# A norm moved into the stage before it, first scores split in halves, and two output biases added to X once

## The edit

Four places are edited.

1. First stage: matmuls ahead of the loads; the first tile of rows is turned, copied and used before the other seven; the rough pass of batch 0 works in halves of two banks each, its row maxima taken from each half and joined; the addition of the first bias to X is moved behind `write_max`.
2. `norm_stage` is gone. `RowsNorm` does the same arithmetic inside `wide_heads_stage`, for tiles 0 to 6 and then for tile 7, with `keep_busy` matmuls around the last pair.
3. The bias of the second cross-attention and that of the second small heads are loaded on all partitions and added to X by one VectorE instruction each.
4. Semaphore counts follow.

```diff
 # l0_stage
-        recip = sb("recip", [P, H])
+        recip, half_mx = sb("recip", [P, H]), sb("half_mx", [P, 4, 2])
...
+            def first_rough(pe, i):
+                r, half = divmod(i, 2)
+                if i == 0:
+                    pe.wait_ge(ctxT_high, 2)
+                    pe.wait_ge(u_high, 1)
+                if i >= 2:
+                    pe.wait_ge(rough_used, i - 1)
+                for c in range(2 * half, 2 * half + 2):
+                    lo = c * BANK if c < 3 else 3 * BANK - 1
+                    n = min(BANK, CTX - lo)
+                    ins = nc.tensor.matmul(ps[:, MAXB + c, 0:n], Uh[0:DC, 0, r * P:(r + 1) * P],
+                                           cTh[0:DC, 0, lo:lo + n], start=True, stop=True)
+                ins.then_inc(rough_ready, 1)
...
                 pe.sem_inc(probs_used, REUSE)
+                pe.wait_ge(buffers_set, 3)
+                for _ in range(8):
+                    nc.tensor.matmul(ps[:, SB, 0:256], m.ones[0:1, 0:P], m.ones[0:1, 0:256], start=True, stop=True)
                 pe.wait_ge(x_loaded, 32)
                 fold_queries(pe)
-                turn_rows(pe)
+                turn_rows(pe, range(0, 1))
                 first_u(pe)
-                for r in range(4):
-                    rough(pe, 0, 0, r)
-                    second_u(pe, 2 * r)
-                    second_u(pe, 2 * r + 1)
+                turn_rows(pe, range(1, PAIRS))
+                for i in range(8):
+                    first_rough(pe, i)
+                    if i >= 1:
+                        second_u(pe, i - 1)
+                second_u(pe, 7)
                 fold_values(pe)
                 turn_max(pe, 0, 0)
...
+                copy_rows(0, 0, 1)
                 for n in range(2):
                     scale_u(act, n)
+                copy_rows(1, 1, 4)
+                copy_rows(2, 4, 8)
...
-                split_T_high(dve, 0, 0)
+                    if t == 0:
+                        split_T_high(dve, 0, 0)
                 dve.wait_ge(u_copied, 2)
                 split_u_high(dve, 0, 0)
-                for r in range(4):
-                    take_max(dve, 0, 0, r)
-                    if r == 2:
-
-                        dve.wait_ge(vo_loaded, 48)
-                        V.tensor_tensor(m.X[:], m.X[:], m.bo0[:].unsqueeze(1).broadcast_to([P, PAIRS, D]), ALU.add
-                                        ).then_inc(x_steps, 1)
+                for i in range(8):
+                    dve.wait_ge(rough_ready, i + 1)
+                    r, half = divmod(i, 2)
+                    V.tensor_reduce(half_mx[:, r, half:half + 1],
+                                    ps[:, MAXB + 2 * half:MAXB + 2 * half + 2, :].rearrange("p c n -> p (c n)")[
+                                        :, 0:(2 * BANK, CTX + 1 - 2 * BANK)[half]],
+                                    axis=AX.X, op=ALU.max).then_inc(rough_used, 1)
+                dve.wait_ge(rough_used, 8)
+                V.tensor_tensor(mx[:, 0, :], half_mx[:, :, 0], half_mx[:, :, 1], ALU.max).then_inc(rough_used, 1)
                 write_max(dve, 0, 0)
                 split_u_high(dve, 1, 1)
                 split_T_high(dve, 1, 1)
+                dve.wait_ge(vo_loaded, 48)
+                V.tensor_tensor(m.X[:], m.X[:], m.bo0[:].unsqueeze(1).broadcast_to([P, PAIRS, D]), ALU.add
+                                ).then_inc(x_steps, 1)
 # small_heads_stage
-                    nc.tensor.matmul(ps[:, 7, P:2 * P], oT[:], wo[:], start=True, stop=bo is None
-                                     ).then_inc(y_ready.sem, 1)
-                    if bo is not None:
-                        nc.tensor.matmul(ps[:, 7, P:2 * P], m.ones[0:1, 0:P], bo[:], start=False, stop=True
-                                         ).then_inc(y_ready.sem, 1)
+                    nc.tensor.matmul(ps[:, 7, P:2 * P], oT[:], wo[:], start=True, stop=True).then_inc(y_ready.sem, 1)
...
                     add_bias(0, 2)
                     front(0)
+                    V.tensor_tensor(m.X[:], m.X[:], bo[:].unsqueeze(1).broadcast_to([P, PAIRS, D]), ALU.add
+                                    ).then_inc(x_updated.sem, 1)
                     add_bias(1, 6)
                     front(1)
+class RowsNorm:
+    SPLIT = 7
+    GROUPS = ((0, 4), (4, 7), (7, 8))
...
+    def sums(self, dve, part):
+        V, (lo, hi), first = self.nc.vector, self.tiles(part), 4 * part
+        ve, mean, var = self.ve[:, lo:hi], self.mv[:, lo:hi, 0], self.mv[:, lo:hi, 1]
+        self.steps.wait(dve, first + 1)
+        for t in range(lo, hi):
+            ins = V.bn_aggr(self.mv[:, t, :], self.st6[:, t, :])
+        ins.then_inc(self.steps.sem, 1)
...
+    def root(self, pool, part):
+        lo, hi = self.tiles(part)
+        self.stats_ready.wait(pool, part + 1)
+        self.nc.gpsimd.tensor_tensor(self.rstd[:, lo:hi], self.ve[:, lo:hi], self.m.nhalf[:, 0:hi - lo], ALU.pow
+                                     ).then_inc(self.rstd_ready.sem, 1)
+
+    def rows(self, dve, part):
+        lo, hi = self.tiles(part)
+        self.rstd_ready.wait(dve, part + 1)
+        for t in range(lo, hi):
+            self.nc.vector.scalar_tensor_tensor(out=self.out[:, t, :], in0=self.src[:, t, :], scalar=self.rstd[:, t:t + 1],
+                                                in1=self.gain[:], op0=ALU.mult, op1=ALU.mult
+                                                ).then_inc(self.rows_ready.sem, 1)
...
 # wide_heads_stage, PE behind the loop over pairs
+                sm.less_ready.wait(pe, 2 * PAIRS)
+                keep_busy(nc, m, 5, 11)
                 turn_probs(PAIRS - 1)
+                keep_busy(nc, m, 5, 4)
                 values_product(PAIRS - 1)
+                norm.turn(pe, 0, 2)
+                norm.turn(pe, 1, 3)
+                keep_busy(nc, m, 5, 2)
                 output(PAIRS - 1)
+                keep_busy(nc, m, 5, 10)
+                norm.copied.wait(pe, 1)
+                norm.turn(pe, 2, 2)
+                keep_busy(nc, m, 5, 6)
...
 # ... and VectorE (ScalarE copies the three groups of turned rows, GpSimd has root(0) behind the last divide)
+                    if t == PAIRS - 1:
+                        dve.wait_ge(ao_ready, PAIRS - 2)
+                        norm.stats(dve, 0, PAIRS - 2)
...
                 attn_out(PAIRS - 2)
+                dve.wait_ge(ao_ready, PAIRS - 1)
+                norm.stats(dve, PAIRS - 2, PAIRS - 1)
+                norm.sums(dve, 0)
+                norm.rows(dve, 0)
                 attn_out(PAIRS - 1)
+                dve.wait_ge(ao_ready, PAIRS)
+                norm.stats(dve, PAIRS - 1, PAIRS)
+                norm.sums(dve, 1)
+                norm.rows(dve, 1)
 # l1_stage
-                nc.tensor.matmul(ps[:, OB, 0:D], attnT[:], m.wo1[:], start=True, stop=False)
-                nc.tensor.matmul(ps[:, OB, 0:D], m.ones[0:1, 0:P], m.bo1[:], start=False, stop=True
-                                 ).then_inc(y_made.sem, 1)
+                nc.tensor.matmul(ps[:, OB, 0:D], attnT[:], m.wo1[:], start=True, stop=True).then_inc(y_made.sem, 1)
...
+                rows_normed.wait(dve, PAIRS)
+                chain.mark(V.tensor_tensor(m.X[:], m.X[:], m.bo1[:].unsqueeze(1).broadcast_to([P, PAIRS, D]), ALU.add))
                 chain.mark(V.tensor_scalar(floor[:], m.ctx_ve[:], 64 * EPS_RMS ** 2, None, ALU.mult))
 # build
-            norm_stage(nc, m, "n3", m.AO, m.Y, m.xT, "rms", 1e-5, gain=m.gain2)
```

More of the change, by code:

```diff
@@ L77, in keep_busy @@
         nc.tensor.matmul(m.ps[:, bank, :], m.ident_bf[:], m.causal_bf[:], start=True, stop=True)
[L80 to L179, removed]
@@ L304, in _ @@
                     reload_nat(b, 2 + b)
-                rows_turned.wait(sp, 2)
+                rows_turned.wait(sp, 3)
                 for dst, src in m.loads[m.n_first_loads:]:
@@ L330, in fold_values, with turn_rows @@
                 ins.then_inc(nv_made, 1)
-            def turn_rows(pe):
-                for t in range(PAIRS):
+            def turn_rows(pe, tiles):
+                for t in tiles:
                     rows_normed.wait(pe, t + 1)
                     ins = nc.tensor.transpose(ps[:, OB + t // 4, (t % 4) * P:(t % 4 + 1) * P], m.Y[:, t, :], m.ident[:])
-                    if t % 4 == 3:
+                    if t in (0, 3, 7):
                         ins.then_inc(rows_turned.sem, 1)
@@ L351, in second_u @@
                 pe.wait_ge(u_copied, h + 1 if h >= 2 else h + 1)
+                if h == 0:
+                    xT_ready.wait(pe, 2)
                 if h == 2:
-                    xT_ready.wait(pe, 2)
+                    xT_ready.wait(pe, 3)
                 bank = SB + h % 2
@@ L368, in rough @@
                     pe.wait_ge(u_high, j + 1)
-                if not (isinstance(j, int) and j == 0 and r == 0):
-                    pe.wait_ge(rough_used, 4 * j + r)
-                if r == 0 and not (isinstance(j, int) and j == 0):
+                pe.wait_ge(rough_used, 4 * j + r + 5)
+                if r == 0:
```

(97 more changed lines are left out.)

## What the kernel has to compute

```python
def _layernorm(x, axis=-1, eps=1e-05):
    m = jnp.mean(x, axis=axis, keepdims=True)
    v = jnp.var(x, axis=axis, keepdims=True)
    return (x - m) / jnp.sqrt(v + eps)

# first cross-attention (8 heads of 64)
sim = jnp.einsum('bihd,bjhd->bhij', q, k) * SCALE
attn = jax.nn.softmax(sim, axis=-1)
...
return out @ Wo + bo

# wide heads, then the norm ahead of the experts
attn_out = ctx @ o_w + o_b + xn
an = _rmsnorm(attn_out, gamma2)            # x / sqrt(mean(x * x) + EPS) * gamma
shared = jax.nn.gelu(an @ sh_w1 + sh_b1, approximate=False) @ sh_w2 + sh_b2
logits = an @ router_w + router_b
...
return shared + routed + an + attn_out

# second cross-attention
return out @ Wo.T + bo
```

## The kernel as it stood

| | before |
|---|---|
| median of 3 runs | 1135.83 us |
| lowest, highest | 1131.84, 1137.1 us |
| the profiled execution: its time | 1133.46 us |
| the profiled execution: its span | 1131.7 us |
| granted TensorE clock, mean (1 is full) | 0.979 |
| PE, PEld busy in the span | 1069.7 us (95%), 842.4 us (74%) |
| DVE, ACT, POOL busy | 781.2 us (69%), 567.8 us (50%), 599.7 us (53%) |

### Profiler output for the unedited kernel

How to read it: one execution, slowest core, us unless ns; L and a number is a source line. 1 busy time by engine, 2 the same in 40 slices (tenths; PEclk the granted TensorE clock), 3 DMA queues, 4 the chain that set the end, 5 groups by cost and what they waited for, 6 DMA issues and landing times. The chain is left out here.

```text
span 1131.7 us, 20716 instructions
## 1 busy us (share of the span) xinstructions
PE 1069.7 (95%) x7129; PEld 842.4 (74%) x7129; DVE 781.2 (69%) x1909; ACT 567.8 (50%) x988; POOL 599.7 (53%) x506
## 2 busy tenths in 40 slices
PE   5999999999999989899997999989999989999998
PEld 4667777777777766656665899867999976769897
DVE  5466777867778687669983799967888875841112
ACT  3577777677767754524442433345444433552431
POOL 5366777757776646445774134366666644521110
PEclk9899999999999999999998999989999999999999
DMA  6236113111232000032200233172535402001110
GB/s 143 44 78 157 44 43 87 43 43 43 54 76 44 1 1 1 1 80 67 53 21 1 68 86 87 45 177 67 126 98 132 111 1 56 1 1 38 38 37 19
DMA packets 115858, 65.56 MB, mean 58 GB/s; under 512 B 91356, under 2 KB 110921, under 8 KB 115785
## 3 DMA queue, kind: packets, MB, share of 16 engines
q1 hardware_dynamic: 115784, 64.62, 24.0%
HBM read 63.86 MB, written 0.52 MB: 57 GB/s over the span
## 5 line engine op out<-in xcount | busy, mean ns | idle before, releaser
L565 POOL TENSOR_TENSOR l_probs_low<-l_probs,l_probs_high 128x512 fp32r<-128x512 f32 x96 | 128.5, 1339 | 130.7 <-ACT l_probs L520 130.6
L519 ACT ACTIVATE l_probs_high<-ps 128x512 fp32r<-128x512 f32 (+1 forms) x208 | 124.8, 600 | 85.4 <-PE ps L400 84.1
L638 DVE TENSOR_REDUCE l_mx<-ps 128x1 fp32r<-128x1602 f32 x64 | 116.8, 1825 | 65.6 <-PE ps L377 65.6
L2592 DVE SCALAR_TENSOR_TENSOR X<-ps,gates,X 128x128 f32<-128x128 f32 x328 | 88.4, 342 | 105.8 <-PE ps L2463 105.5
L2520 ACT ACTIVATE e_hid<-ps,e_b 128x1024 f32<-128x1024 f32 x68 | 75.9, 1117 | 116.0 <-PE ps L2453 116.0
L666 DVE TENSOR_TENSOR l_probs_low<-l_probs,l_probs_high 128x512 fp32r<-128x512 f32 (+1 forms) x112 | 119.1, 1068 | 16.8 <-ACT l_probs L520 16.4
L2463 PEld LDWEIGHTS ps<-e_w,e_hid 128*128 128x128 f32 x1088 | 125.4, 192 | 3.9 <-ACT e_hid L2520 1.8
L2463 PE MATMUL ps<-e_w,e_hid 128*128 128x128 f32 x1088 | 127.0, 276 | 0.0
L520 ACT ACTIVATE l_probs<-ps 128x512 f32<-128x512 f32 (+1 forms) x208 | 123.8, 595 | 0.0
L398 PE MATMUL ps<-l_u_high,l_ctxT_high 97*128 97x512 f32 (+1 forms) x208 | 90.1, 433 | 1.3 <-issue 0.8
L2383 POOL CAST e_w_high<-e_w 128x128 fp32r<-128x128 f32 (+1 forms) x41 | 14.8, 362 | 139.0 <-issue 83.6
(11 more groups left out here) (376 smaller groups left out, 2456.8 us busy)
## 6 DMA issues: line engine op xcount, KB each, us to landing
l_ctxT<-in_ctxT SPq DMA_DIRECT2D x32, 600.4 KB, 5.0
ctx_nat<-in_ctx SPq DMA_DIRECT2D x16, 576.0 KB
l_ctx<-in_ctx SPq DMA_DIRECT2D x16, 576.0 KB
wide_context<-in_ctx SPq DMA_DIRECT2D x9, 576.0 KB
e_w<-in_w SPq DMA_DIRECT2D x18, 256.0 KB, 3.0
e_w<-in_w SPq DMA_DIRECT2D x64, 64.0 KB, 2.0
e_context<-in_ctx SPq DMA_DIRECT2D x7, 576.0 KB
X<-in_x SPq DMA_DIRECT2D x1, 512.0 KB, 3.9
```

The lines of the kernel that those rows point to most:

```text
L519: nc.scalar.activation(ph[0:r, s, :], score, ACT.Exp).then_inc(probs_high, 1)
L565: return nc.gpsimd.tensor_tensor(out, x, high, ALU.subtract)
L638: nc.vector.tensor_reduce(mx[:, b, r:r + 1], ps[:, MAXB:MAXB + 4, :].rearrange("p c n -> p (c n)")[:, 0:CTX + 1], axis=AX.X, op=ALU.max).t ...
L2592: V.scalar_tensor_tensor(out=m.X[:, tile, :], in0=ps[:, bank + tile // 4, (tile % 4) * P:(tile % 4 + 1) * P], scalar=m.gates[:, tile, e:e ...
```

## Expected

The edited places were taken to lie where little else can run, so savings pass straight to the end. About 5 us (first stage), 8 (norm) and 1 (biases) gave 14: 1135.8 - 14 = 1122 us, range 1116 to 1129.

## On the chip

The kernel now needs 1.4% less time.

The changed kernel took 1117.83 us (median of 4 runs, 1116.62 to 1120.38), against 1134.17 us before (median of 4, one run more than ahead of the change). The ratio is 0.9861, with a 95% interval of 0.9834 to 0.9889, so 15.8 us less. The kernel is faster; the forecast was 1122 us.

What follows compares the result with a forecast made beforehand.

Steps and rivals of the forecast that it cites:

- Norm: From the last attention output of the wide heads to the router: moved and better-clocked work saves about 8 us in sum.
- 7 us from seven tiles: End of the wide heads: seven of eight tiles fit VectorE's idle 11.10 us, about 4 us stays, saving 7 us.
- 1.5 us from a last output at full clock: End of the wide heads: the last output's sixteen matmuls, 3.79 us at the slow clock, may save 1.5 us kept warm.
- Start: First stage: faster folding, earlier row tile, rough passes in halves and the moved bias addition save about 5 us in sum.
- with matmuls ahead of them I expect about half: First stage: the sixteen folding matmuls, 3.70 us at the slow clock, take about half with matmuls ahead of them.
- the 1.5 us for the row tile turned first: First stage, on the way to U: turning one row tile first takes another 1.5 us or so out.
- the overlap of rough scores and maxima: First stage, four rough passes: halves cut the period from 2.92 to about 2.5 us, saving 1.5 us in all.
- Moving the addition of the first bias: First stage: the 1.22 us bias addition on X moves to a stretch where VectorE is free.
- Biases: Second cross-attention and second small heads: bias matmuls go, additions to X come, net saving 1 us.
- the charge for VectorE: Near the start of both later stages: VectorE spends 1.22 us on X, perhaps in the way, reducing the saving.
- about 2 us of issue in each: Both later stages: removing sixteen bias matmuls in each, 3.9 us busy but overlapped, saves about 2 us of issue each.
- The way to the other side: Slow-clock fill delays the wide heads' last pair, X additions delay both later stages: about 1138 us; slower by over 0.5%: 0.03.

## Review

### Why the prediction was right, and which of its steps were not

The direction, the main cause and the total were right: 14 us were forecast and 15.8 us measured (ratio 0.9861, interval 0.9834 to 0.9889). **The main cause is the norm of the wide heads' output, which now runs inside the stage while VectorE would otherwise wait**: with this part alone the kernel took 1123.88 us, 8.8 us less than before. The biases alone gave 4.4 us and the start alone 1.9 us; the three add up to 15.1 us, so within the intervals they do not touch each other. The traces give about 9.1 us for the norm (24.0 us from the last exponentials to the router, as a mean of four kernels with the old norm, and 14.9 us now), 1.9 us for the start and 5.0 us for the biases, 16.0 us together. Two of the three sizes were wrong, in opposite directions: the start was forecast 3.1 us too high and the biases 3.4 us too low. That the total came out within 2 us of the forecast is luck, as these two errors cancel.

**Norm: 8 us forecast, 8.8 us measured.** The mechanism was right. The forecast had 7 us from seven tiles being normed in VectorE's idle 11.10 us, and 1.5 us from a last output at full clock, 8.5 us by its own terms. In the trace the stretch from the last attention output to the router fell from 10.9 to 4.6 us, which is 6.3 us (4 us were forecast to be left). The last output fell from 3.79 to 1.95 us; the two groups of matmuls ahead of it, which the forecast left out, fell too, from 1.94 to 1.06 and from 1.98 to 1.16 us. What was misread is what the added idle-filling matmuls do for the last output: with them alone left out it took 2.13 us, behind the transposes of the norm, which now stand in front of it. From the last exponentials to behind the first expert's matmuls the fill is worth 1.5 us in the traces; in the time, with 0.9874 of before against 0.9861 and intervals that overlap, it does not show.

**Start: 5 us forecast, 1.9 us measured (interval of the ratio 0.9967 to 0.9998).** About 3 us were to come ahead of the rough scores, and none did: from the start of the folding matmuls to the rough pass it is 9.8 us, and 9.4 to 10.0 us in four kernels with the old start. That the rough pass started 0.4 us earlier in the changed kernel (18.36 instead of 18.74 us) is owed to a load that came sooner in that execution (folding started at 8.55 instead of 9.13 us). The first step that failed is "with matmuls ahead of them I expect about half" for the folding matmuls. They took 3.73 us behind 7.19 us of matmuls of one row, as slow as with none (3.70 us). With warm-up matmuls of 128 rows in their place the folding took 1.99 us; so it had been the clock, and the form of the warm-up was at fault (rows, type and columns differed, and which of them matters is not shown). The Trainium skill, "TensorE: Matmul & The Clock Gate", section "What's actually happening", says that the default state is throttled and that activity releases the throttle. The trace agrees for the matmuls of 128 rows, and differs for those of one row, which kept TensorE busy for 7.19 us.

The second step that failed is the 1.5 us for the row tile turned first. It brought the matmuls of U 0.7 us closer to the folding (1.1 us behind its end instead of 1.8), but with one transpose ahead of them they took 3.70 us, where with eight ahead of them they took 2.7 to 3.3 us in four kernels with the old order. They stayed slow, at 3.60 us, with the 128-row warm-up too, behind waits of 1.38 and 0.73 us.

The third step, the overlap of rough scores and maxima, was forecast with 1.5 us and gave 1.9 us, the whole gain of the start (33.58 - 18.74 = 14.84 us from the rough pass to the exact scores before, 31.31 - 18.36 = 12.95 us after). Its period fell further than forecast, to 2.09 us and not 2.5: the forecast added 1.0 and 1.51 us of matmuls as though they stood behind each other, but in the trace the four groups of one period last 0.73, 0.86, 0.77 and 0.81 us, 3.17 us together, and overlap. In return the wait behind the last maximum grew from 3.3 to 4.1 us, as U, the value weights and their copies are then what the exact scores wait for. Moving the addition of the first bias gave nothing: it had lain inside a wait, with a period of 2.92 us around it (25.58 to 28.50 us) like the others.

**Biases: net 1 us forecast, 4.4 us measured (0.9961, interval 0.9946 to 0.9975).** The step that failed is the charge for VectorE. The gain from the matmuls, forecast as "about 2 us of issue in each" stage, was 0.41 us for each of eight pairs in the second cross-attention, 3.3 us, and 0.21 us for each in the second small heads, 1.7 us: 5.0 us instead of 4. From those 4 us the forecast took 3, more than the two additions over X last (1.22 us each; by its own terms 1.6 us were left, not 1). And they cost nothing that shows: the one in the second cross-attention falls into a wait of VectorE that was 4.58 us long and is 3.41 us long with it, and in the second small heads the kernel with the biases alone is 3.55 us ahead of the kernel before both in front of its addition (ScalarE's copy of turned rows at 942.41 instead of 945.96 us) and at the first turned output behind it (956.83 instead of 960.38 us). The shape of the matmuls counts beside their number: with as many bias matmuls but 128 rows a pair of the second cross-attention took 20.88 us instead of 21.06, and 20.65 with none.

**The way to the other side** was an added fill that runs at the slow clock and delays the last pair, together with additions over X that delay two stages. The fill ran at a granted clock of 1.00 (from 600 to 606 us), and the additions delayed nothing. Its 1138 us was not worked out from any term.

Not settled: whether the 128-row warm-up is worth in the time (0.9847 against 0.9861) the 1.5 us that its trace shows, and whether the fill is worth its own 1.5 us. Both need more runs than were made.

### What to carry to other kernels

A stage that begins when the last tile of another is done is worth taking apart: whatever concerns the earlier tiles belongs into the idle time of the engine that waits for the last one, and what is left is one tile's chain. Judge a warm-up by the duration of the first real matmuls behind it, not by how long it kept TensorE busy, and look for waits between the two. A gain read from one pair of traces can hold a load that came sooner: count from an event that both kernels share, and over several traces. A bias of one row added by TensorE in a stage that TensorE paces can cost twice, once for its issue and once for its shape; add it once where VectorE has slack, or hold it on all partitions.

### What the runs showed of the hardware that was not expected

- Sixteen fp32 matmul instructions of one row, 7.19 us of them, left the clock where it was: the next sixteen took 3.73 us. Seventeen bf16 ones of 128 rows, 5.27 us, raised it: 1.99 us.
- The granted clock reads 1.00 from 8 to 12 us in the changed kernel, although the folding matmuls took 3.73 us there and 1.99 us behind the other warm-up. Durations are the better witness at the start of a trace.
- In the second cross-attention, from the start of the projection to the start of the next group, it is 0.22 us with nothing between, 0.44 us with two matmul instructions of 128 rows between and 0.73 us with two of one row.
- VectorE's scaling of row tiles was held up beside GpSimd. Eight tiles took 2.14 us before, ahead of GpSimd's work, none longer than 0.35 us; seven took 5.04 us beside GpSimd's two subtractions (3.71 us). The median tile still took 0.34 us, but the slowest took 2.12 us: single instructions were held up, not all of them slowed. No run took GpSimd's work away, so the cause is read from the coincidence alone. The Trainium skill, "GPSIMD Engine Reference", section "1. Specifications", says that GpSimd shares its SBUF interfaces with VectorE, with contention for VectorE's instructions in a 2-port perf mode or with two SBUF inputs. This trace agrees that VectorE can be held up beside GpSimd; in which mode these instructions ran the trace does not show. In the kernel with the 128-row warm-up it is the next limit: U's copy was done at 15.49 us, but its rounding on VectorE started at 16.25 us, right behind the last of these tiles (11.29 us and 5.05 us).
